# Copying the turned rows ahead of the relu in the experts stage, with the tile loops written out

**Profiler page.** One profiled execution on the slowest core, in us unless ns is written; L12 is line 12 of the kernel. 1 busy time (PEld: TensorE's weight loads), 2 busy tenths in 40 slices (PEclk: granted clock), 3 DMA queues, 4 the chain that ended last, 5 costly groups with the idle time before them and its releaser, 6 DMA issues. The chain is left out here.

```text
span 2379.1 us, 40695 instructions
## 1 busy us (share of the span) xinstructions
PE 1960.6 (82%) x10738; PEld 1609.2 (68%) x10739; DVE 1494.2 (63%) x3450; ACT 1232.4 (52%) x2773; POOL 659.1 (28%) x765
## 2 busy tenths in 40 slices
PE   7787685469899889999889989889989870999991
PEld 4465473358778777778777778778778640888881
DVE  5566676347778877777877777877778753122212
ACT  2533422147667666667666667667667630233330
POOL 1112222223332332332332332332332315000005
PEclk9797897589999999999999999999999985999996
DMA  8000000042422422422422432432422205333225
GB/s 274 0 0 0 0 0 0 24 98 50 98 71 45 99 71 47 99 71 45 98 72 47 95 71 48 95 72 49 98 71 45 45 4 189 102 104 114 87 85 153
DMA packets 87254, 168.42 MB, mean 71 GB/s; under 512 B 18839, under 2 KB 62648, under 8 KB 85688
## 3 DMA queue, kind: packets, MB, share of 16 engines
q1 hardware_dynamic: 72648, 152.83, 24.9%
q0 software_dynamic: 3072, 8.39, 1.1%
q10 hardware_dynamic: 11376, 5.41, 0.9%
HBM read 134.21 MB, written 21.89 MB: 66 GB/s over the span
## 5 line engine op out<-in xcount | busy, mean ns | idle before, releaser
L898 POOL TENSOR_SCALAR probs<-probs,recip 128x128 f32<-128x128 f32 (+7 forms) x512 | 383.7, 751 | 930.8 <-DVE recip L1128 930.2
L1036 ACT ACTIVATE probs<-scores,low 128x128 f32<-128x128 f32 (+7 forms) x512 | 381.7, 746 | 138.5 <-DVE low L1123 78.1
L1123 DVE CUSTOM_DVE_ANT_0 scores<-scores,near 128x128 f32<-128x128 f32 (+7 forms) x512 | 390.2, 762 | 12.9 <-PE scores L951 6.1
L1044 ACT CAST pt_hi<-turned 128x512 fp32r<-128x512 f32 (+2 forms) x640 | 333.3, 521 | 120.1 <-PE turned L961 109.9
L1133 DVE TENSOR_TENSOR pt_lo<-turned,pt_hi 128x512 fp32r<-128x512 f32 (+2 forms) x640 | 385.2, 607 | 12.4 <-ACT pt_hi L1044 9.5
L961 PE MATMUL turned<-ident,probs 128*128 128x128 f32 x2304 | 383.3, 275 | 7.3 <-DVE pt_lo L1133 6.8
L980 PE MATMUL outs<-pt_hi,v 128*128 128x512 f32 (+2 forms) x640 | 283.6, 443 | 84.1 <-DVE o_t L1139 55.5
L961 PEld LDWEIGHTS turned<-ident,probs 128*128 128x128 f32 x2304 | 285.0, 141 | 60.3 <-DVE pt_lo L1133 18.7
L950 PE MATMUL scores<-k_hi,q 128*128 128x512 f32 (+2 forms) x768 | 285.4, 372 | 23.5 <-issue 14.7
L951 PE MATMUL scores<-k_lo,q 128*128 128x512 f32 (+2 forms) x768 | 264.9, 353 | 0.0
L981 PE MATMUL outs<-pt_lo,v 128*128 128x512 f32 (+2 forms) x640 | 235.8, 368 | 0.0
(11 more groups left out here) (223 smaller groups left out, 3556.5 us busy)
## 6 DMA issues: line engine op xcount, KB each, us to landing
weights<-in_w_moe SPq DMA_DIRECT2D x41, 2048.0 KB
k_hi<-k_hi SPq DMA_DIRECT2D x96, 256.0 KB, 2.9
k_lo<-k_lo SPq DMA_DIRECT2D x96, 256.0 KB, 4.3
w_raw<-in_w_qkv SPq DMA_DIRECT2D x16, 768.0 KB, 4.5
near<-bias_rows SPq DMA_DIRECT2D x64, 128.0 KB, 2.1
q_swap<-q SPq DMA_DIRECT2D x32, 256.0 KB, 4.9
q<-q SPq DMA_DIRECT2D x32, 256.0 KB, 4.2
q<-q_swap SPq DMA_DIRECT2D x32, 256.0 KB, 3.0
```

The lines of the kernel that those rows point to most:

```text
L898: nc.gpsimd.tensor_scalar(rows[:], rows[:], recip[:, n:n + 1], 1.0, ALU.mult, ALU.mult).then_inc(s_nm, 1)
L1036: nc.scalar.activation(probs[g][r][:], scores[n % 2][:, 0:width], ACT.Exp, bias=low[:, n:n + 1], scale=-1.0, accum_out=total[:, n:n + 1]). ...
L1044: nc.scalar.copy(hi[:, cols], turned[m % 2][:, out]).then_inc(s_th, 1)
L1123: nc.vector.tensor_tensor_reduce(cols, cols, near[n // NB][:, SEQ - width:], 1.0, 3.0e38, ALU.add, ALU.min, low[:, n:n + 1]).then_inc(s_lo ...
```

**Starting point.**

| what | before |
|---|---|
| time, median of 3 runs | 2383.6 us (2371.97 to 2388.55) |
| span of the profiled execution | 2379.1 us |
| mean granted TensorE clock of the profiled execution | 0.915 |
| experts loop, 2040 to 2118 us of the span | TensorE busy 75.12 of 78.00 us, granted clock 1.00 |
| ScalarE and VectorE in that stretch | busy 25.59 and 16.57 us |

**Reference program.**

```python
logits = xt @ Wr + br
probs = jax.nn.softmax(logits, axis=-1)
gate = jnp.max(probs, axis=-1)
idx = jnp.argmax(probs, axis=-1)
h1 = jnp.maximum(jnp.einsum('th,ehf->etf', xt, W1) + b1[:, None, :], 0.0)   # 256 -> 1024
ye = jnp.einsum('etf,efh->eth', h1, W2) + b2[:, None, :]                    # 1024 -> 256
onehot = jax.nn.one_hot(idx, n_exp, dtype=xt.dtype)
y = jnp.einsum('te,eth->th', onehot, ye) * gate[:, None]
```

**Modification.** In ScalarE's loop the copy of the turned rows and the load of a later tile's rows move from behind the relu to in front of it, in the loop and in its tail. The four tile loops, of SyncE, TensorE, ScalarE and VectorE, become Python loops, so that all tiles are written out as straight code with constant tile numbers.

```diff
@@ sync @@
-                if not isinstance(tile, int):
+                if tile > 0:
                     sp.wait_ge(s_y, tile)
...
-            with sp.Fori(0, (TILES - 1) // 2) as turn:
+            for turn in range((TILES - 1) // 2):
@@ tensor @@
-            with pe.Fori(0, (TILES - 3) // 2) as turn:
+            for turn in range((TILES - 3) // 2):
@@ scalar @@
-            with act.Fori(0, (TILES - 3) // 2) as turn:
+            for turn in range((TILES - 3) // 2):
                 for n in range(2):
                     tile = turn * 2 + n
+                    copy_x(tile + 2, n)
+                    load_x(tile + 4, n)
                     relu(tile + 1, 1 - n, turn + 1 + n)
                     act.wait_ge(s_hc, tile + 4)
                     load_b1(tile + 3, 1 - n)
-                    copy_x(tile + 2, n)
-                    load_x(tile + 4, n)
             for tile in range(TILES - 3, TILES - 1):
-                relu(tile + 1, (tile + 1) % 2, (tile + 1) // 2 + 1)
                 if tile + 2 < TILES:
                     copy_x(tile + 2, tile % 2)
+                relu(tile + 1, (tile + 1) % 2, (tile + 1) // 2 + 1)
@@ vector @@
-                if not isinstance(tile, int) or tile >= 2:
+                if tile >= 2:
                     dve.wait_ge(s_h, tile - 1)
...
-            with dve.Fori(0, (TILES - 3) // 2) as turn:
+            for turn in range((TILES - 3) // 2):
```

**Effect.**

| what | before | after |
|---|---|---|
| time, median of 5 runs | 2383.6 us (2371.97 to 2388.55) | 2361.03 us (2359.11 to 2370.49) |
| profiled execution: own time; span; mean granted clock | span 2379.1 us; 0.915 | 2370.49 us; span 2368.4 us; 0.908 |
| first p_h to last p_y of the experts stage, profiled execution | 309.6 us | 291.2 us |

What follows compares the result with a forecast made beforehand. TensorE was taken to set the pace in the experts loop, held up by ScalarE's late copy. A gain of 15 us less 2 us for late weights takes 2383.6 us down about 13, to 2370 us, range 2357 to 2388.

Steps and rivals of the forecast that it cites:

- The cause: Experts loop: TensorE starts p_h only after ScalarE's late copy to x_t; idle time at most 0.3 us a tile.
- The gain per tile: Experts loop: a pass falls from 7.77 to the tail's 7.35 us, 0.42 us times about 35 passes, 15 us.
- late weights: Experts stage: faster tiles leave expert-weight transfers less slack; VectorE waited seven times, up to 4.7 us; 2 us taken off.
- the feared code fetches: Written-out loops: code fetches stall TensorE, perhaps fifteen more packets at 2 to 3 us exposed each, 30 to 45 us.
- its other side: Whole kernel: code fetches outweigh the 15 us gain, time about 2405 us; chance of slower by over 1% 0.11.

**Why the prediction was right, and which term was too small.**

The prediction forecast 2370 us and 13 us of gain; the time fell to 2361.03 us, a ratio of 0.992 (0.9901 to 0.9939), and the experts stage of the profiled execution became 18.4 us shorter.

**The cause was named rightly.** It said that TensorE starts each tile's hidden products (p_h) late because ScalarE copies the turned rows (x_t) only behind the relu, a wait, a value load and the issue of the bias transfer. The runs show the order to be the main cause: with the copy moved and the hardware loops kept, the kernel took 2363.55 us against 2381.21, a ratio of 0.9929, and the stage lost 18.7 us; with the loops written out and the copy left in its old place the ratio was only 0.9969. The rows were to be ready some 3 us before they are wanted; they were, by 2.9 us. The cause is narrower still than the relu: with the copy left behind the relu, but ahead of the wait, the value load and the issue, the kernel took 2360.12 us, 0.9908. What held TensorE up were the 1.16 us that these put between the end of the relu and the copy; the relu's own 2.2 us alone did not. Which of the three counts most was not tried.

**The gain per tile was mis-sized: 0.42 us predicted, 0.54 measured.** The prediction took the distance from one hidden layer's start to the next in the loop's tail, 7.35 us, for a tile without a wait. But that pass began behind a wait. The loop before shows what such a start costs (start, length, operation; PEld is a weight load):

```profile
2156.96 3.65 PEld L1521 LDWEIGHTS p_h<-x_t,w 128*128 128x128 f32 x32 [0.66 <-ACT x_t L1576]
2156.96 3.84 PE L1521 MATMUL p_h<-x_t,w 128*128 128x128 f32 x32 [0.26 <-ACT x_t L1576]
...
2160.64 0.38 PE L1511 MATMUL p_x<-ident,x_in 128*128 128x128 f32 x2
```

The first weight load of the hidden products starts with the first product there, both at 2156.96 us; in the changed kernel it starts 0.21 us ahead (2155.89 and 2156.10), while products of the tile before still run. From the start of the hidden products to the transposes then takes 3.58 us (2156.10 to 2159.68), not 3.68. So the tail's 7.35 us held 0.1 us of the very cost that goes, and the floor is 7.25 us. The loop's 35 passes took 7.79 us each (2040.14 to 2312.70), so the gain is 0.54 us, or 18.9 us in all. One pass with late weights gives 1.1 us of that back, and the passes ahead of the loop and behind it add 0.6: together the 18.4 us. The idle time charged to the wait, 0.3 us a tile, was smaller again, since it counts neither the slower start nor the overlap with the end of the products before it. With the loops written out and the copy in its old place it was only 0.7 us in all tiles together, though each tile still took 0.33 us too long.

The Trainium skill, TensorE: Matmul & The Clock Gate, in Step-by-step: what each phase is for, says that TensorE pulls weight loads ahead of matmuls that are still in flight. The trace agrees: 0.21 us ahead in the changed kernel, none behind a wait.

**Late weights cost half of what was taken off for them, and the feared code fetches did not show.** For expert weights that come too late the prediction took 2 us off. The seven waits of VectorE stayed about as they were (31.7 us in all before, 32.4 after), and one reached TensorE, which then began the tile's products 0.92 us late:

```profile
2228.30 1.23 DVE L1682 COPY w<-weights 128x2048 f32 x1 [6.37 <-DMA weights<-in_w_moe]
...
2229.63 3.81 PE L1521 MATMUL p_h<-x_t,w 128*128 128x128 f32 x32 [0.92 <-issue]
```

That transfer took 10.0 us from issue to use, the other six 7.8 to 8.1; the pass took 8.32 us, 1.1 more than the rest. For code fetches the prediction feared, on its other side, some fifteen more packets at 2 to 3 us each, 30 to 45 us. The written-out loops fetched 27 more packets of code over the kernel, but no run shows such a price: TensorE has no gap beside that of the weights, and the stage took 291.2 us written out and 290.9 us with hardware loops in the same order. Whether the fetches slowed that one transfer was not tried; with the loops written out and the copy in its old place as many packets were fetched, and the seven transfers took 7.9 to 8.6 us.

The Trainium skill, Runtime: NRT & Kernel Launch, in Instruction fetch mechanics, says that the code of a long kernel is streamed in blocks of 16 KiB, and that the cost of passing from one to the next is mostly hidden. The trace agrees on the cost, and on the size for one of the two queues (0.25 MB in 15 packets in the loop); the packets of the other were half that (0.11 MB in 13).

**What the prediction had left out:** it gave the written-out loops no gain of their own, since TensorE showed no gap at a branch. Alone they saved 7 us (2374.15 against 2381.21, and 7.2 us of the stage), on ScalarE: the loop's register operations stood between the hidden products and the relu, and among the instructions ahead of the copy, and both lay on the ring that set the pace, from the hidden products through relu and copy to the next hidden products. With the copy moved, the ring is no longer what ends last, and that saving is covered: 18.7 us by the order and 7 us by the loops make 18.4 us together, not 26.

**What to carry to other kernels.**

An engine that is 96% busy can still be paced by a ring through another that is busy a third of the time, as ScalarE was: read the chain for one turn, and look for sequencer work (waits, value loads, transfer issues) that stands in program order ahead of a short operation which another engine awaits. Here moving that operation ahead of the sequencer work was enough, and the loop did not have to be written out for it. Size such a wait by a pass that has no wait at its start as well as at its end; the idle time that a profile charges to it can be far too small.

**What the runs showed of the hardware.**

- Behind a wait for its last operation, a value load and a transfer issue took 1.16 us of ScalarE between two operations in a hardware loop and 1.10 us in straight code; neither counts as busy time. With no such wait, ScalarE's queue issued a transfer 1.56 us before the copy that stood ahead of it began.
- In the hardware loop two register operations for wait values put 0.16 us between the end of the hidden products and the relu; in straight code the relu began 3.88 us after the products' start instead of 4.03.
- An f32 `matmul` call left two records: the hidden layer's 16 calls show as x32, the result's 8 as x16.
- Behind a wait, the hidden products took 3.68 us to the next operation, and 3.58 us where their first weight load could start 0.21 us ahead of them.
- TensorE ran the two-tile hardware loop as fast as straight code once nothing else held it: 7.25 us a tile both times.
